# Second cross-attention with folded weights, the context itself as keys and values, and a new order of work

**Trace summary.** How to read it: one execution, slowest core, us unless ns; L and a number is a source line. 1 busy time by engine, 2 the same in 40 slices (tenths; PEclk the granted TensorE clock), 3 DMA queues, 4 the chain that set the end, 5 groups by cost and what they waited for, 6 DMA issues and landing times.

```text
span 495.7 us, 6535 instructions
## 1 busy us (share of the span) xinstructions
PE 347.8 (70%) x2045; PEld 250.9 (51%) x2045; DVE 377.0 (76%) x953; ACT 306.0 (62%) x520; POOL 113.3 (23%) x137
## 2 busy tenths in 40 slices
PE   0579899999999834767665898887599850000597
PEld 0437777888898821433333577675344310000297
DVE  6868768787787626799997258888458799989963
ACT  2467456567666634778877555655387998665161
POOL 2121593101120036333480346520000000100000
PEclk9999889999999965567767579999599995555699
DMA  6630000000000000000000000000000000000023
GB/s 148 171 87 2 1 1 1 0 3 1 1 1 3 1 0 0 1 1 2 1 0 1 1 1 1 1 2 0 0 0 1 1 1 0 0 0 0 0 67 105
DMA packets 16184, 7.53 MB, mean 15 GB/s; under 512 B 4948, under 2 KB 16022, under 8 KB 16151
## 3 DMA queue, kind: packets, MB, share of 16 engines
q1 hardware_dynamic: 15111, 6.59, 5.1%
q10 hardware_dynamic: 1040, 0.52, 0.4%
HBM read 5.02 MB, written 2.10 MB: 14 GB/s over the span
## 4 chain that ended last, share of the span: by engine, by line
PE 41%; DVE 29%; issue 14%; ACT 12%; POOL 2%; DMA 1%; POOLq 0%; ACTq 0%; DVEq 0%
PE bank L902 6%; PE bank L928 5%; PE bank L573 3%; DVE scratch L1580 3%; ACT arena L1146 2%; DVE umaxs L1837 2%; DVE arena L1854 2%; DVE bst L1491 2%; DVE xh L1413 2%; PE bank L514 2%; PE bank L605 2%; PE bank L621 2%; ACT arena L1154 2%; PE bank L604 2%; PE bank L529 1%
## 5 line engine op out<-in xcount | busy, mean ns | idle before, releaser
L935 PE MATMUL bank<-wgT,wuT 128*128 128x512 bf16 x16 | 5.4, 509 | 57.2 <-DVE arena L1890 57.2
L1319 ACT ACTIVATE scratch<-arena,magic_cols,scales 128x1536 f32<-128x1536 f32 x14 | 23.0, 1663 | 23.8 <-DVE scales L1792 9.9
L449 POOL PARTITION_ALL_REDUCE amax<-pmax x5 | 3.3, 654 | 139.6 <-DVE pmax L1878 40.1
L1062 ACT ACTIVATE arena<-bank 128x256 f32<-128x256 f32 x32 | 12.3, 385 | 35.3 <-PE bank L590 35.3
L935 PEld LDWEIGHTS bank<-wgT,wuT 128*128 128x128 bf16 x16 | 1.9, 123 | 61.0 <-issue 60.4
L1276 ACT ACTIVATE arena<-bank 128x512 f32<-128x512 f32 x48 | 26.8, 592 | 7.7 <-PE bank L902 7.7
L723 PE MATMUL bank<-ident,arena 128*128 128x128 f16 x128 | 16.3, 270 | 19.9 <-ACT arena L1146 19.1
L1138 ACT ACTIVATE arena<-bank,arena 128x512 f32<-128x512 f32 x32 | 21.4, 685 | 14.2 <-PE bank L713 14.1
L1052 ACT ACTIVATE arena<-bank,arena 128x205 f32<-128x205 f32 x64 | 29.8, 522 | 0.4 <-DVE arena L1452 0.4
L573 PE MATMUL bank<-arena 128*128 128x205 f32 x128 | 28.4, 346 | 0.0
L338 POOL TENSOR_TENSOR X<-X,bo_all 128x512 f32<-128x512 f32 x8 | 10.2, 1279 | 71.3 <-DVE xh L1413 64.3
(11 more groups left out here) (239 smaller groups left out, 1160.4 us busy)
## 6 DMA issues: line engine op xcount, KB each, us to landing
out_x<-X SPq DMA_DIRECT2D x8, 256.0 KB, 2.3
X<-in_x SPq DMA_DIRECT2D x3, 512.0 KB, 5.5
X<-in_x ACTq DMA_DIRECT2D x1, 512.0 KB, 5.4
scratch<-in_ctx SPq DMA_DIRECT2D x2, 231.0 KB
scratch<-in_ctx SPq DMA_DIRECT2D x1, 462.0 KB
XT<-in_L_ffn_w_gate SPq DMA_DIRECT2D x1, 256.0 KB, 5.1
XT<-in_L_ffn_w_up SPq DMA_DIRECT2D x1, 256.0 KB, 5.3
XT<-in_L_ffn_w_down SPq DMA_DIRECT2D x1, 256.0 KB, 5.4
```

Of the source, the lines that this page charges most:

```text
L1319: f(tmp[s], GATE[:, :, bass.ds(n * TOK, TOK)], ACT.Identity, bias=MC, scale=scale).then_inc(sig(name), 1)
```

**Starting point.**

| | before |
|---|---|
| time, median of 2 runs | 494.55 us (494.49 to 494.61) |
| profiled execution: its own time, span | 497.49 us, 495.7 us |
| mean granted TensorE clock, profiled execution | 0.83 |
| PE busy | 347.8 us (70%) |
| DVE busy | 377.0 us (76%) |
| ACT busy | 306.0 us (62%) |
| POOL busy | 113.3 us (23%) |

**Task.**

```python
x = x + cross_attention_0(ctx, layernorm(x), mask)     # x is (32, 128, 128), ctx is (32, 77, 96)
x = x + ffn_0(layernorm(x))                            # 8-bit activations, ternary weights, 512 wide
# second cross-attention, the place of the change
x1 = layernorm(layernorm(x), ln1_g, ln1_b)
x2 = layernorm(ctx, ln2_g, ln2_b)
q, k, v = x1 @ Wq + bq, x2 @ Wk + bk, x2 @ Wv + bv
attn = softmax(q @ k.T * 128 ** -0.5)
x = x + (attn @ v) @ Wo + bo
# last feed-forward: every quantisation has one scale for the whole tensor
h = quantise(layernorm(x))                             # needs max |x| over all 32 batches
gate, up = quantise(h @ Wg.T), quantise(h @ Wu.T)
x = x + quantise(quantise(gate * sigmoid(gate)) * up) @ Wd.T
```

**Patch.**

- Before the first feed-forward's loop, POOL multiplies the layer norm's gains into Wq, Wk and Wv. During its steps 1 and 2, PE and ACT multiply the weights together: Wq by Wk transposed (with the biases as an extra column), and Wv by Wo.
- The normalised context, with a row of ones below its transpose (97 rows), stands as keys, and untransposed as values. There are no products for keys and values per group any more, and no affine of the context.
- The transposes of the last feed-forward's weights move into steps 3 to 5 of the first feed-forward.
- ACT normalises for the last feed-forward (four activations of 128x128 per group) with a shift column from DVE. Its transpose has a PSUM bank of its own.
- The last step of the first feed-forward is written out, with the first groups of the attention between its parts. In the attention, projections run three groups ahead, scores two, and the normalisation follows three behind. POOL's order is turned with it.

```diff
-        craw = scratch[0:SC, 0:2, :].rearrange("p a w -> p (a w)")[:, 0:B * DC].rearrange("p (b d) -> p b d", b=B)
+        craw = part([SC, B, DC + 1])
...
+            pool.wait_ge(sig("w1_loaded"), 16 * 4)
+            pool.wait_ge(sig("vectors_loaded"), 16 * N_VEC)
+            for name in ("kss_ready", "q_ready", "vl_ready"):
+                pool.wait_ge(sig(name), NG)
+            pool.tensor_copy(b1_cols, vec["L1_xattn_ln1_b"][:].to_broadcast([D, 2]))
+            pool.tensor_copy(b2_cols, vec["L1_xattn_ln2_b"][:].to_broadcast([DC, 2]))
+            for w, src, g in ((w1s[0], wq1, "L1_xattn_ln1_g"), (w1s[1], wk1, "L1_xattn_ln2_g"),
+                              (w1s[2], wv1, "L1_xattn_ln2_g")):
+                last = pool.tensor_scalar(w, src[:], vec[g][:], None, ALU.mult)
+            last.then_inc(sig("w1s_ready"), 1)
...
-            for m in range(2):
-                a1_deviation(m)
-                a1_normalised(m, m)
-            for n in range(NG - 2):
-                a1_output_bias(n)
-                a1_deviation(n + 2)
-                a1_normalised(n + 2, n % 2)
-            a1_output_bias(NG - 2)
-            a1_output_bias(NG - 1)
+            a1_deviation(0)
+            for n in range(-2, NG + 3):
+                if 0 <= n - 3 < NG:
+                    a1_output_bias(n - 3)
+                if n + 2 < NG:
+                    a1_normalised(n + 2, n % 2)
+                if n + 3 < NG:
+                    a1_deviation(n + 3)
...
+            def fold_transposed():
+
+                pe.wait_ge(sig("f0_xqT_ready"), 3)
+                pe.wait_ge(sig("w1s_ready"), 1)
+                pe.wait_ge(sig("w1_loaded"), 16 * 4)
+                tp(PS[7][:, 0:128], w1s[0], ident[:])
+                for i in range(2):
+                    tp(PS[7][:, 128 + DC * i:128 + DC * (i + 1)], w1s[1 + i], ident[0:DC, 0:DC])
+                for i, w in enumerate((wk1, wv1)):
+                    mm(PS[7][:, 320 + 2 * i:322 + 2 * i], lhsT=w[:], rhs=b2_cols, start=True, stop=True)
+                mm(PS[7][:, 324:326], lhsT=wq1[:], rhs=b1_cols, start=True, stop=True).then_inc(sig("fold_ready"), 1)
+
+            def fold_multiplied():
+
+                pe.wait_ge(sig("f0_xqT_ready"), 4)
+                pe.wait_ge(sig("fold_copied"), 1)
+                mm(PS[7][:, 0:DC + 1], lhsT=QT, rhs=KVT[:, 0, :], start=True, stop=True)
+                mm(PS[7][0:DC + 1, 98:100], lhsT=KVT[:, 0, :], rhs=qb_cols, start=True, stop=True)
+                mm(PS[7][0:DC + 1, 128:256], lhsT=KVT[:, 1, :], rhs=wo1[:], start=True, stop=True
+                   ).then_inc(sig("fold_ready"), 1)
+
+            blocks = (wg1_n, wu1_n, wd1_n.rearrange("p (c i) -> p c i", c=F1C))
+
+            def blocks_transposed(i):
+
+                pe.wait_ge(sig("f0_xqT_ready"), 5 + i)
+                pe.wait_ge(sig("block_ready"), i + 1)
+                for c in range(F1C):
+                    last = tp(PS[7][:, c * 128:(c + 1) * 128], blocks[i][:, c, :], ident[:])
+                last.then_inc(sig("blockT_ready"), 1)
...
             def a1_queries(m):
 
-                pe.wait_ge(sig("a1_lnT_ready"), m + 1)
-                if m >= 1:
-                    pe.wait_ge(sig("a1_q_copied"), m)
-                mm(PS[3][:], lhsT=wq1[:], rhs=lnT1, start=True, stop=True).then_inc(sig("a1_q_ready"), 1)
-
-            def a1_scores(n, s):
-
-                pe.wait_ge(sig("a1_q_copied"), n + 1)
-                pe.wait_ge(sig("a1_k_copied"), n + 1)
-                if n >= 1:
+                pe.wait_ge(sig("a1_xT_copied"), m + 1)
+                pe.wait_ge(sig("fold_copied"), 2)
+                if m < 2:
+                    pe.wait_ge(sig("f0_h_ready"), tile_count(NG - 1, 2 + m))
+                else:
+                    pe.wait_ge(sig("a1_u_copied"), m - 1)
+                mm(PS[2 + m % 2][0:DC + 1, :], lhsT=wqk, rhs=xT1, start=True, stop=True).then_inc(sig("a1_u_ready"), 1)
+
+            def a1_scores(n):
+
+                pe.wait_ge(sig("a1_u_copied"), n + 1)
+                if n == 0:
+                    pe.wait_ge(sig("f0_xqT_ready"), NG)
+                elif n == 1:
+                    pe.wait_ge(sig("f0_hqT_ready"), pair_count(NG - 1, 1))
+                else:
                     pe.wait_ge(sig("a1_sub_ready"), n)
                 for j in range(GT):
-                    last = mm(PS[4][:, j * SC:(j + 1) * SC], lhsT=q1[s][:, j * 128:(j + 1) * 128],
-                              rhs=k1[s][:, j * SC:(j + 1) * SC], start=True, stop=True)
+                    last = mm(PS[7 if n == 0 else 4][:, j * SC:(j + 1) * SC], lhsT=u1[n % 2][:, j * 128:(j + 1) * 128],
+                              rhs=cT[:, n * CTOK + j * SC:n * CTOK + (j + 1) * SC], start=True, stop=True)
                 last.then_inc(sig("a1_s_ready"), 1)
...
+            def a1_context(n):
+
                 pe.wait_ge(sig("a1_pt_copied"), n + 1)
+                if n == 0:
+                    pe.wait_ge(sig("f0_x_added"), tile_count(NG - 1, 3))
+                else:
+                    pe.wait_ge(sig("a1_zT_copied"), n)
                 for j in range(GT):
-                    last = tp(PS[5][0:SC, j * 128:(j + 1) * 128], Pn[s][:, j, :], ident[:])
...
-            def a1_output(n):
-
-                pe.wait_ge(sig("a1_ot_copied"), n + 2)
-                pe.wait_ge(sig("a1_x_added"), n + 1)
-                for j in range(GT):
-                    last = mm(PS[7][:, j * 128:(j + 1) * 128], lhsT=OT1[:, j * 128:(j + 1) * 128], rhs=wo1[:],
+                    last = mm(PS[7][:, j * 128:(j + 1) * 128], lhsT=ZT[:, j * 128:(j + 1) * 128], rhs=wvo,
                               start=True, stop=True)
                 last.then_inc(sig("a1_y_ready"), 1)
...
+            last = NG - 1
+            gate_up(last, last % 2, 2)
+            gate_up(last, last % 2, 3)
+            down(last - 1, 2)
+            down(last - 1, 3)
+            hidden_transposed(last, 0)
+            a1_x_transposed(0)
+            down(last, 0)
+            down(last, 1)
+            a1_queries(0)
+            a1_x_transposed(1)
+            hidden_transposed(last, 1)
+            a1_scores(0)
+            a1_queries(1)
+            down(last, 2)
+            down(last, 3)
+            a1_x_transposed(2)
+            a1_scores(1)
+            a1_queries(2)
+            for n in range(NG + 3):
+                if n + 3 < NG:
+                    a1_x_transposed(n + 3)
+                if 0 <= n - 1 < NG:
+                    a1_context(n - 1)
+                if n < NG:
+                    a1_probs_transposed(n)
+                if n + 2 < NG:
+                    a1_scores(n + 2)
+                if n + 3 < NG:
+                    a1_queries(n + 3)
+                if 0 <= n - 1 < NG:
+                    a1_output(n - 1)
+                if 0 <= n - 3 < NG:
+                    f1_x_transposed(n - 3)
...
+            def f1_normalise(m):
+                act.wait_ge(sig("f1_nmr_ready"), m + 1)
+                if m >= 1:
+                    act.wait_ge(sig("f1_xT_ready"), m)
+                    act.wait_ge(sig("f1_xmax"), m)
+                for j in range(GT):
+                    b = m * GT + j
+                    last = f(xh4[:, j, :], X[:, b, :], ACT.Identity, bias=nmr[:, j:j + 1], scale=rstd[:, b:b + 1])
+                last.then_inc(sig("f1_xh_ready"), 1)
...
+            for n in range(-1, NG + 4):
+                if 0 <= n - 4 < NG:
+                    f1_copy_xT(n - 4)
+                if n + 1 < NG:
+                    a1_exp(n + 1)
+                if 0 <= n - 1 < NG:
+                    a1_copy_zT(n - 1)
+                if n + 3 < NG:
+                    a1_copy_xT(n + 3)
+                if 0 <= n - 3 < NG:
+                    f1_normalise(n - 3)
+                if 0 <= n < NG:
                     a1_copy_pt(n)
-                if prev:
-                    inverse_deviation(n - 1, 3)
-                if front:
-                    a1_queries(n + 1, 1 - s)
-                if cur:
-                    a1_copy_ot(n)
-                if front:
-                    a1_exp(n + 1)
-                if prev:
-                    f1_copy_xT(n - 1)
-
-            act.sem_inc(sig("a1_pt_copied"), 1)
-            act.sem_inc(sig("a1_ot_copied"), 1)
-            act.sem_inc(sig("f1_XT_ready"), 1)
-            a1_step(-1, 1, prev=False, cur=False)
-            a1_step(0, 0, prev=False)
-            for n in range(1, NG - 1):
-                a1_step(n, n % 2)
-            a1_step(NG - 1, 1, front=False)
-            a1_step(NG, 0, cur=False, front=False)
+                if 0 <= n - 2 < NG:
+                    a1_log_variance(n - 2)
+                if n + 3 < NG:
+                    a1_queries(n + 3)
+                if 0 <= n - 2 < NG:
+                    a1_inverse_deviation(n - 2)
...
+            def f1_shift(m):
                 dve.wait_ge(sig("rstd_ready"), m + (NG + 3))
-                dve.wait_ge(sig("f1_xT_ready"), m + 1)
```

(260 more changed lines are left out.)

177 lines of the change are left out of this document (38 added, 139 removed).

**After the run.** The edit saved 4.4% of the run time.

The changed kernel takes 477.29 us (median of 11 runs, 469.64 to 478.92) against 495.34 us for the kernel before (10 runs, 490.05 to 497.23). The ratio is 0.9559, with a 95% interval of 0.9505 to 0.9613: about 21.8 us less. The ratio leaves slow runs out, and of the changed kernel's eleven these are six, at 477 to 479 us, so it shows more gain than the two medians, which are 18.1 us apart. The profiled execution took 476.91 us, with a span of 475.1 us against 495.7.

What follows compares the result with a forecast made beforehand. The attention was taken as bound by a dependent round of 8.01 us, then by PE and ACT taking turns at 6.2 us. Terms: 12.5 + 6 - 3 = 15.5 us less, so 479 us, range 472 to 487.

Steps and rivals of the forecast that it cites:

- the dependent round: Second cross-attention: four batches advance every 8.01 us with no engine full; the rest is hand-overs in one dependent round.
- the stage's start: Start of the second cross-attention: block transposes (PE 2.13 us) and DVE's 6.99 us wait move into first feed-forward; 6 us won.
- the period: Second cross-attention, time per group of four batches: 8.01 us falls to 6.2, winning 12.5 us in seven periods.
- the drain: End of the second cross-attention, after the last softmax: claimed to stay as it is, with no term in the sum.
- the turns with ScalarE: Attention's new round: PE (about 5.0 us) and ACT (near 5 us) take turns and set the 6.2 us period.
- The folding's charge: First feed-forward's steps, now holding folding and block transposes: some 4 us of ACT copies, of which 3 us are charged.
- The way to the other side: Attention rounds: PE's clock stays lower, PE's 5 us become 10, about 505 us; slower by over 2% given 0.04.
- The normalisation on ScalarE: Attention groups: normalisation (2.08 us) leaves DVE, which falls to about 4.4 us with the affine; ACT's four activations estimated 1.4.

**Why the prediction was right, and which of its steps were not.**

The forecast was 479 us, 15.5 us less than before, and the kernel takes 477.29 us, by the ratio of 0.9559 some 21.8 us less. That the dependent round could be broken and the stage's start moved into the feed-forward held. What sets the new round did not, and two terms missed their size in opposite directions: the period by 12.8 us, the drain by 6.5 us. That the forecast lies so near is in part luck.

**The main cause.** Two things together: an order that looks ahead, and engines with less work in each group. Together they ran at 0.9559 of the time before (21.8 us less). The new order alone, with the keys, the values and the context's affine computed again and the normalisation back on VectorE, ran at 0.9907 (4.6 us less). The lighter work in the old order, without keys, values and affine in six of eight groups and with the normalisation on ScalarE, ran at 1.0004 (nothing). In the old order a group takes 8.01 us, since the maximum of X, the softmax, the transposes and the normalisation wait for each other; with the keys and values left out it still takes 7.69 us, and with the normalisation moved to ScalarE as well 7.88 us. In the new order TensorE never waits from 290 to 303 us, and a group takes as long as TensorE's own work: 4.48 us, or 6.38 us with the keys and values put back, of which TensorE waits 0.36. Neither is the main cause by itself.

The two are not alike, though. From the first group's scores to the last, 54.8 us went by before, 55.0 with the lighter work alone, 39.6 with the new order alone and 29.5 with both. So the order breaks the round by itself, 15.2 us of the 25.3, and the lighter work brings its 10.1 us only behind it. The order alone pays for it elsewhere: its drain is 8.2 us longer than before's, and its first feed-forward, which still holds the folding, 3.3 us; its start wins 4.6 us. That makes 8.3 us by the two traces, and over all runs it is the 4.6 us of the ratio.

**The period: the round is broken, but not by turns.** It was said that a group would take 6.2 us, with TensorE and ScalarE taking turns, worth 12.5 us in seven periods. The steady round is 4.48 us, and TensorE alone sets it, busy for 13.00 of 13 us. From the first group's scores to the last the time fell from 54.8 to 29.5 us, 25.3 us. TensorE's own work was estimated at 5.0 us a group from busy time, and 1.2 us on top were for the turns with ScalarE, which three groups of look-ahead hide.

**The drain does not stay.** It was said that the part behind the last softmax stays as it is. It grew from 13.6 to 20.1 us, 6.5 us. It goes with the order: three kernels in the old order have 13.6 to 14.7 us there, five in the new order 20.1 to 24.3. The normalisation for the last feed-forward now trails three groups behind, and when the last scores are done five groups still go through ScalarE (1.54 to 1.65 us in the chain for the four activations of each), 2.9 to 3.8 us apart. With the normalisation back on VectorE the drain is no shorter, 23.0 us. Period and drain together gave 18.8 us instead of 12.5.

**The start: right.** 6 us were counted. From the last step of the first feed-forward to the first scores the kernel went from 19.2 to 13.0 us, 6.2 us. The Trainium skill, "Perfetto Trace Analysis", section "Optimization Strategy", says that interleaving regimes in which different engines are the most contended may help. This case's traces agree: at this seam VectorE had stood for 6.99 us, and its wait for the first scores is 2.40 us now. TensorE's clock, which the forecast did not name here, changed as well: from 272 to 290 us it was granted 0.50 before, and in the changed kernel 0.70 up to 284 us and 1.00 from there. How much of the 6.2 us goes with it no run shows.

**The folding's charge: near, a little low.** 3 us were charged, of 4 us of copies on ScalarE for which the forecast showed no row; the trace shows 3.6 us of them. In the two traces the first feed-forward grew from 63.0 to 68.4 us, 5.4 us; over eight traces the kernels with this work in it take 3.8 us longer on average, and without it the kernel ran at 0.9477 of the time before instead of 0.9559, about 4.1 us, with intervals that overlap a little.

The traces add up: 25.3 - 6.5 + 6.2 - 5.4 is 19.6 us, and 0.5 us ahead of the first feed-forward and 0.6 us behind the attention make the spans' difference of 20.6 us, within rounding.

**The way to the other side did not come.** It was that shorter rounds would leave TensorE waiting more, so that its clock would stay at the lower of its two levels (1.2 and 2.4 GHz), for about 505 us (a sum that leaves out the 3 us charged for the folding). The granted clock was 1.00 from 290 to 316 us: with the new order TensorE waits less. In the drains it did fall, to 0.64 in the kernel before, 0.90 in the changed one, and 0.67 where VectorE normalised in the new order.

**The normalisation on ScalarE.** The forecast took 2.1 us of it off VectorE, and it was worth having there: with it back on VectorE in the new order the kernel ran at 0.9748, a loss of 9.4 us by the ratio and 7.6 us in the attention by the traces. From 303 to 316 us VectorE was busy for 12.83 of 13 us, and TensorE for 9.95 instead of 12.01.

**What to carry to other kernels.**

When the chain of waits goes round several engines and none is full, taking work from them gains at most what stands in the chain, here 3.0 us or nothing; look ahead first, then each microsecond taken from the engine that has become full counts in every round. Price such a pipelined stage by the start-to-start time of the full engine's pieces in the chain, not by its busy time plus hand-overs. Then price the drain: what is put some groups behind to shorten the round comes back at the end, 6.5 us here.

**What the runs showed of the hardware.**

VectorE's four normalisations of 128x128 values (subtract and multiply by columns, float32) took 1.11 us with GpSimd idle and 4.58 us beside a row of GpSimd's bias additions, more than twice the 2.08 us that the rounds of the kernel before showed. ScalarE takes 1.63 to 1.65 us for the same four, in either order and with GpSimd busy or idle. The Trainium skill, "SBUF — State Buffer", section "Who interferes with whom", says that a VectorE instruction in a two-port mode and a GpSimd instruction contend, and that the one issued later is blocked for the whole of the other. The trace agrees in that each of VectorE's four cost about 1.15 us here (4.58 / 4), near the 1.28 us of one of GpSimd's additions (6.41 / 5).

Where TensorE's records overlap, the busy time of a group's products, summed by line, is above what they cost in a full stream: the context product of the changed kernel is 1.04 us long by its record (start 296.38) and the next piece follows it 0.88 us later in the chain.
